# x1 transposes and router products in the values' PSUM bank, value chunks at steps 0 and 1

## The chip, the core and the metric

The kernel runs on one core of a Trainium2 chip. The metric is the device time of one execution, in microseconds. Five engines work side by side, each through its own instructions in program order: TensorE (PE in the rows; its weight loads PEld), VectorE (DVE), ScalarE (ACT), GpSimd (POOL) and SyncE (SP), which here only starts transfers. They wait for one another by semaphores.

## What is computed

One layer over 32 sequences of 256 tokens with 128 features: attention with 16 heads, a layer norm, then a mixture of 8 experts of which each token uses 2, and a second layer norm.

```python
q = einsum('qdh,bcd->bhcq', Q, x) * sq       # k and v in the same way
att = where(causal, einsum('bhcq,bhCq->bhcC', q, k) / 64, -inf)
y = einsum('bhcC,bhCv->bhcv', softmax(att), v)
z = einsum('dvh,bhcv->bcd', W, y) * const
x1 = layernorm(x + z)
top_w, top_idx = top_k(softmax(x1 @ Wg), 2)  # weights normalised to sum 1
ffn = sum over the 2 experts of w_e * (silu(x1 @ W1_e) * (x1 @ W3_e)) @ W2_e
out = layernorm(x1 + ffn)
```

## The kernel before

Attention and routing come first (to about 1108 us), then the experts, then the last sums and norms. The change lies in the attention phase.

The attention phase is a hand-written software pipeline of steps. One step serves one pair of heads of one batch: 8 pairs a batch, 32 batches. The loop body (trip) has 16 steps, k = 0 to 15, for two batches. The first and the last of the 16 trips are written out, the 14 between run in a loop. `hp = k % 8` is the place in the batch. `At` (L324) tells each engine what belongs to a step, and offsets say which pair: `at.pair(-4)` is the pair of four steps ago.

TensorE's order in a step (`step` at the end of its program): wait until ScalarE has copied q and k of this pair out of the bank T (`qk_ready`); `aux`, the extra work of the step; `scores` of this pair; `transpose_p` of the pair three steps back; `aux_gone`, a wait until what `aux` left in T is copied out; `project`, q and k of the next pair into T; `values` of the pair four steps back into Y; at hp 4 `mix`, the output product into Z. T is a PSUM bank of its own; Y and Z are the halves of one other bank, YZ.

`aux` (L1232) holds, all in T: at hp 0 the two transposes of the normed x1 of the batch two back, at hp 1 its router logits, at hp 2, 3, 5 and 6 a quarter of this batch's values (`v_chunk`: three matmuls of 512 columns; the table is `V_AT`), and once a trip, at k = 12, the running counts of the routing (`ASSIGN`).

ScalarE's order: the exponentials of the pair before, first head; at k = 11 the exponential of the difference of the two best logits (L761, `egap`), which waits for VectorE; `y_copy` of Y (L703); `aux_copy` (x1T L710, logits L715, a value chunk L695); the exponentials of the second head (L731); `qk_copy` (L682).

VectorE's order: mask and maximum of this pair's scores (L922), two copies of transposed p (L855) with the inverse sums between; at k = 9 `choose_first`, at k = 10 `choose_second` (best and second expert of the 512 tokens of the two batches, a chain of small instructions ending in the gap, L976), at k = 12 the places in the lists. In the last trip parts of the expert table stand ahead of the maxima of steps 1 to 4. GpSimd scales p (L552), norms x1 at hp 5 and 6 and scatters list entries from k = 12 on.

How the waits count: `y_done` counts finished `values`, and `y_copy` and VectorE's copy of p read it; `x1T_evac` and `lg_ready` count the copies of x1T and logits; `v_evac` those of chunks.

Of the kernel before, what the change touches and what calls it, by code (L numbers as in the profile page):

```python
# [11 lines left out]
ACT = mybir.ActivationFunctionType  # L12
AX = mybir.AxisListType

P = 128
# [16 lines left out]
def layer_phase(nc, ctx, keep, xT, x, wq, wk, wv, wz, wg, w1, w3, w2, x1_half, slot_list, y, out):  # L32
# [8 lines left out]
    NB, C, D = x.shape  # L41
    N = NB * C
    E = wg.shape[1]
# [3 lines left out]
    NP = H // 2  # L47
    CHOOSE, ASSIGN, SCATTER = NP + 1, NP + 4, NP + 4
    VC = 4
    V_AT = {2: 0, 3: 1, 5: 2, 6: 3}  # L50
    SCATTERS = [(0, 4), (4, 5), (5, 6), (6, 8)]
    PB = 4
    TC = C // P
# [38 lines left out]
    x1_cur = [sb(f"x1_cur{i}", [P, TC, D]) for i in range(2)]  # L92
    x1T_sb = sb("x1T_sb", [P, C])
    wg_sb = sb("wg_sb", [P, E])
    lg = sb("lg", [P, GROUPS // 2, E])
# [55 lines left out]
    wg2_sb = sb("wg2_sb", [P, E])  # L151
    eps = sb("eps", [P, TC])
    ident = keep["ident"]
# [3 lines left out]
    T = ctx.enter_context(nc.psum_tensor("psT", [P, 512], F32))  # L157
    PT = ctx.enter_context(nc.psum_tensor("psPT", [P, 1024], F32))
    YZ = ctx.enter_context(nc.psum_tensor("psYZ", [P, 512], F32))
    Y, Z = YZ[:, 0:C], YZ[:, C:C + TC * D]  # L160
# [29 lines left out]
    y_done = sem("y_done")  # L190
# [119 lines left out]
    def wait(eng, s, count):  # L310

        if not isinstance(count, int) or count > 0:
            eng.wait_ge(s, count)
# [9 lines left out]
    class At:  # L323
# [18 lines left out]

        def v_piece(self):

            return V_AT.get(self.hp) if self.has_batch(0) else None

        def has_route(self, hp):

# [142 lines left out]
    def _(pool):  # L491
# [101 lines left out]
        def step(at):  # L593
            if at.hp == 6 and at.has_batch(-1):
                j = at.bpar(-1)
                b = at.batch(-1)

                if not (at.first and at.kb < 3):
                    wait(pool, x1_stored[j], at.i * 16 + ((at.kb - 1) // 2) * 16)
                    wait(pool, x1T_done, b - 1)  # L600
                pool.wait_ge(cen_done, b + 1)
                pool.wait_ge(half_done, b + 1)
                nc.gpsimd.tensor_tensor(x1_cur[j][:], x1_cen[j][:], rstd_half[j][:].unsqueeze(2).to_broadcast([P, TC, D]),
                                        ALU.mult).then_inc(x1_ready, 1)
            if at.has(-1):
                scale(at)
            if at.last and at.k == NP:
                pool.wait_ge(slots_landed[0], 16)
                for j in range(2):
                    pool.wait_ge(x1_stored[j], 16 * (LAST - 1))  # L610
            if at.last and NP <= at.k < NP + G:
                gather(at.k - NP)
            if at.first:
                split_piece(at.k)
            if at.has_route(CHOOSE + 1):
                advance(at.trip())
            if at.k % (2 * NP) >= SCATTER and at.has_route(at.k % (2 * NP)):
                for g in range(*SCATTERS[at.k % (2 * NP) - SCATTER]):
                    scatter(at.trip(), g)
            if at.hp == NP - 1 and at.has_batch(2):  # L620
                split(at.batch(2), at.bpar(2), (at.i + (at.kb + 2) // 2) * 16 + 16)

            if at.hp == 5 and at.has_batch(-1):
                j = at.bpar(-1)
                b = at.batch(-1)
                wait(pool, stats_done, b + 1)
                nc.gpsimd.tensor_tensor(veps[j][:], mv[j][:, :, 1], eps[:], ALU.add).then_inc(veps_done, 1)
                pool.wait_ge(veps_done, b + 1)
                nc.gpsimd.tensor_tensor(rstd[j][:], veps[j][:], neghalf[:], ALU.pow).then_inc(rstd_done, 1)
                pool.wait_ge(rstd_done, b + 1)  # L630
                nc.gpsimd.tensor_tensor(rstd_half[j][:], rstd[j][:], half[:], ALU.mult).then_inc(half_done, 1)
                nc.gpsimd.tensor_tensor(x1_cen[j][:], r_sb[j][:], mv[j][:, :, 0:1].to_broadcast([P, TC, D]),
                                        ALU.subtract).then_inc(cen_done, 1)
# [39 lines left out]
    def _(act):  # L673
# [31 lines left out]
        def aux_copy(at):  # L705

            if at.hp == 0 and at.has_batch(-2):
                act.wait_ge(x1T_done, at.batch(-1))
                wait(act, logits_done, at.batch(-2))
                nc.scalar.activation(x1T_sb[:], T[:, 0:C], ACT.Copy).then_inc(x1T_evac, 1)  # L710
            if at.hp == 1 and at.has_batch(-2):
                b, jt = at.batch(-2), at.bpar(-2) * TC
                act.wait_ge(logits_done, b + 1)
                wait(act, onehot_ready, at.batch_trip(-2))
                nc.scalar.activation(lg[:, jt:jt + TC], T[:, 0:TC * E].rearrange("p (t e) -> p t e", e=E), ACT.Copy).then_inc(lg_ready, 1)  # L715
            if at.v_piece() is not None:
                v_copy(at.batch(0), at.bpar(0), at.v_piece())
            if at.has_route(ASSIGN):
                act.wait_ge(prefix_done, at.trip() + 1)
                wait(act, place_ready, at.trip())  # L720
                nc.scalar.activation(counts_sb[:], T[:, 0:(GROUPS + 1) * E], ACT.Copy).then_inc(prefix_evac, 1)
# [432 lines left out]
    def _(pe):  # L1154
# [37 lines left out]
        def values(at, off):  # L1192

            n = at.pair(off)
            j = at.par(off)
            hp = at.hp_of(off)
            b_off = (at.k + off) // NP - at.kb
            b = at.batch(b_off)
            jb = at.bpar(b_off)
            if hp % 4 == 0:  # L1200
                pe.wait_ge(v_evac, b * VC + (hp // 2 + 2))
            wait(pe, y_evac, n)
            if hp == 1:
                wait(pe, r_ready, b)
            pe.wait_ge(pT_evac, n * 2 + 2)
            for t in range(TC):
                for h in range(2):
                    cols = slice((2 * hp + h) * HD, (2 * hp + h + 1) * HD)
                    keys = pT_sb[j][:, h * PH + t * C:h * PH + t * C + C - t * P]
                    last = nc.tensor.matmul(Y[h * HD:h * HD + HD, t * P:C], v_sb[jb][:, t, cols], keys,  # L1210
                                            start=(t == 0), stop=(t == TC - 1))
            last.then_inc(y_done, 1)

        def mix(at):

# [15 lines left out]
        def aux(at):  # L1231

            if at.hp == 0 and at.has_batch(-2):
                pe.wait_ge(x1_ready, at.batch(-1))
                wait(pe, lg_ready, at.batch(-2))
                j = at.bpar(-2)
                for t in range(TC):
                    last = nc.tensor.transpose(T[:, t * P:t * P + P], x1_cur[j][:, t], ident[:])
                last.then_inc(x1T_done, 1)
            if at.hp == 1 and at.has_batch(-2):  # L1240
                pe.wait_ge(x1T_evac, at.batch(-1))
                for t in range(TC):
                    last = nc.tensor.matmul(T[:, t * E:t * E + E], x1T_sb[:, t * P:t * P + P], wg2_sb[:], start=True, stop=True)
                last.then_inc(logits_done, 1)
            if at.v_piece() is not None:
                v_chunk(at.batch(0), at.bpar(0), at.v_piece())
            if at.has_route(ASSIGN):
                pe.wait_ge(onehot_ready, at.trip() + 1)
                oh = onehot_b[:].rearrange("p t c e -> p (t c) e")
                nc.tensor.matmul(T[:, 0:GROUPS * E], tri[:], oh.rearrange("p g e -> p (g e)"), start=True, stop=False,  # L1250
                                 skip_group_check=True)

                nc.tensor.matmul(T[:, 0:GROUPS * E].rearrange("p (t c e) -> p t c e", c=2, e=E)[:, :, 1], ones_b[:],
                                 onehot_b[:, :, 0], start=False, stop=False, skip_group_check=True)
                for t in range(GROUPS // 2):
                    after = T[:, (2 * t + 2) * E:(GROUPS + 1) * E].rearrange("p (g e) -> p g e", e=E)
                    last = nc.tensor.matmul(after, ones_b[:], either_b[:, t:t + 1].to_broadcast([P, GROUPS - 2 * t - 1, E]),
                                            start=False, stop=(t == GROUPS // 2 - 1), skip_group_check=True)
                last.then_inc(prefix_done, 1)

        def aux_gone(at):

            if at.hp == 0 and at.has_batch(-2):
                pe.wait_ge(x1T_evac, at.batch(-1))
            if at.hp == 1 and at.has_batch(-2):
                pe.wait_ge(lg_ready, at.batch(-1))
            if at.v_piece() is not None:
                pe.wait_ge(v_evac, at.batch(0) * VC + (at.v_piece() + 1))
            if at.has_route(ASSIGN):
                pe.wait_ge(prefix_evac, at.trip() + 1)  # L1270
# [188 lines left out]
```

## Time and profile before

| | |
|---|---|
| median of 3 runs | 1542.04 us (1543.64, 1537.5, 1542.04) |
| profiled execution | 1539.58 us |
| its span, first to last instruction | 1537.8 us |
| TensorE busy | 1437.3 us (93%) |
| VectorE, ScalarE, GpSimd busy | 60%, 59%, 66% |
| mean granted TensorE clock | 0.98 |

The page gives one profiled execution: the busy time of each engine, its course over the span in 40 slices, and the costliest groups of instructions. Times in the timelines are from the start of the span. Where an instruction waited, its row ends with the idle time before it and what released it. A matmul's duration overlaps the next one's, so the distance between two starts is what a group costs.

### The profile page before, as it was taken

The numbers are of one execution on the slowest core, as the hardware profiler recorded it, in microseconds if no ns is written. First come the engines' busy times: TensorE is split into PE (matmuls) and PEld (weight loads), VectorE is DVE, ScalarE is ACT, GpSimd is POOL, SyncE is SP. The second block draws the span as 40 slices with busy tenths as digits, with TensorE's granted clock in tenths as the row PEclk, the third lists the DMA queues.
The fourth block names the chain that finished last, engine by engine and source line by source line (L and its number), as shares of the span: only waits on it lengthen the run. The fifth ranks groups of instructions, "written<-read, shape, count | busy, mean of one in ns | idle before, by whom it ended". The sixth has DMA issues, their size and how long they took to land. (4 is left out here: it accounts for less than half of the span.)

```text
span 1537.8 us, 40637 instructions
## 1 busy us (share of the span) xinstructions
PE 1437.3 (93%) x11029; PEld 1168.8 (76%) x11029; DVE 924.1 (60%) x4139; ACT 908.0 (59%) x3152; POOL 1014.1 (66%) x1694
## 2 busy tenths in 40 slices
PE   6999999999999999999999999999999999999950
PEld 4877777877777777777777787777778888888840
DVE  4657666576666666675766666677746444444445
ACT  6876666666666666666666666666632222224437
POOL 6866575666667575666667575666767777777742
PEclk9999999999999999999999999999999999999985
DMA  7100000000000000000000000000234545431236
GB/s 237 29 19 12 11 11 10 11 11 16 17 11 11 11 11 11 11 11 21 11 11 11 10 11 11 11 11 16 56 106 155 158 138 159 163 107 53 53 133 218
DMA packets 68711, 80.10 MB, mean 52 GB/s; under 512 B 29696, under 2 KB 55424, under 8 KB 65376
## 3 DMA queue, kind: packets, MB, share of 16 engines
q1 hardware_dynamic: 54304, 55.80, 11.5%
q0 software_dynamic: 13120, 18.72, 4.6%
q10 hardware_dynamic: 1152, 4.19, 0.7%
q14 instruction: 101, 0.83, 0.2%
q8 instruction: 34, 0.56, 0.2%
HBM read 34.22 MB, written 18.23 MB: 34 GB/s over the span
## 5 line engine op out<-in xcount | busy, mean ns | idle before, releaser
L552 POOL TENSOR_TENSOR p_all<-p_all,rinv 128x256 f32<-128x256 f32 (+1 forms) x1024 | 485.4, 505 | 318.9 <-DVE rinv L848 317.9
L922 DVE CUSTOM_DVE_ANT_0 psS<-psS,mask 128x256 f32<-128x256 f32 (+1 forms) x1024 | 335.7, 390 | 264.6 <-issue 182.1
L731 ACT ACTIVATE p_all<-psS,nmax 128x256 f32<-128x256 f32 (+1 forms) x1024 | 422.6, 426 | 3.1 <-DVE nmax L922 3.0
L682 ACT ACTIVATE qk_sb<-psT 128x512 f32<-128x512 f32 x256 | 152.9, 597 | 219.2 <-PE psT L1166 218.3
L855 DVE COPY pT_all<-psPT 128x384 f32<-128x384 f32 x512 | 276.1, 544 | 6.2 <-PE psPT L1189 6.2
L1178 PE MATMUL psS<-qk_sb 64*128 64x256 f32 (+1 forms) x2048 | 237.9, 350 | 5.6 <-ACT qk_sb L682 1.6
L1178 PEld LDWEIGHTS psS<-qk_sb 64*128 64x128 f32 x2048 | 181.1, 187 | 78.6 <-ACT p_all L731 34.4
L1189 PE MATMUL psPT<-ident,p_all 128*128 128x128 f32 x1536 | 226.1, 283 | 5.6 <-POOL p_all L552 4.2
L1210 PE MATMUL psYZ<-pT_all,v_sb 128*64 128x256 f32 (+1 forms) x2048 | 224.3, 340 | 0.5 <-ACT yT_sb L703 0.5
L731 ACT ACTIVATION_READ_ACCUMULATOR p_all<-psS,nmax 128x1 f32 x1024 | 218.3, 213 | 0.0
L1189 PEld LDWEIGHTS psPT<-ident,p_all 128*128 128x128 f32 x1536 | 164.1, 141 | 38.6 <-issue 5.7
L1164 PE MATMUL psT<-xT_hi,w_qkv 128*128 128x256 f32 x512 | 166.2, 325 | 21.5 <-POOL xT_lo L561 11.5
L1210 PEld LDWEIGHTS psYZ<-pT_all,v_sb 128*64 128x64 f32 x2048 | 124.7, 136 | 73.0 <-issue 1.6
L748 ACT ACTIVATE w_raw<-psS 128x512 f32<-128x512 f32 x135 | 80.5, 596 | 167.9 <-PE psS L1294 167.1
L580 POOL DMA_INDIRECT y<-pT_all,slots x135 | 132.0, 977 | 50.8 <-issue 37.2
L703 ACT ACTIVATE yT_sb<-psYZ 128x256 f32<-128x256 f32 x256 | 99.5, 388 | 109.7 <-PE psYZ L1219 99.3
L541 POOL DMA_INDIRECT slot_list<-entry,slot_u x128 | 127.1, 993 | 51.5 <-issue 27.5
L566 POOL DMA_INDIRECT xg<-x_half,slots x135 | 130.0, 963 | 40.3 <-issue 39.1
L1166 PE MATMUL psT<-xT_hi,w_qkv 128*128 128x256 f32 x512 | 145.1, 283 | 0.0
L1165 PE MATMUL psT<-xT_lo,w_qkv 128*128 128x256 f32 x512 | 144.9, 283 | 0.0
L922 DVE DVE_READ_ACCUMULATOR2_ANT nmax<- 128x1 f32 x1024 | 144.6, 141 | 0.0
L892 DVE TENSOR_TENSOR w_raw<-psS,w_raw 128x512 f32<-128x512 f32 x100 | 69.2, 692 | 117.4 <-ACT w_raw L748 115.0
(181 smaller groups left out, 2396.6 us busy)
## 6 DMA issues: line engine op xcount, KB each, us to landing
w_qkv<-f_up SPq DMA_DIRECT2D x25, 1024.0 KB
xT_raw<-in_xT SPq DMA_DIRECT2D x32, 128.0 KB, 2.2
x_res<-in_x SPq DMA_DIRECT2D x32, 128.0 KB, 2.5
w_raw<-in_w SPq DMA_DIRECT2D x16, 256.0 KB, 5.9
x_half<-x_cur SPq DMA_DIRECT2D x32, 128.0 KB, 1.9
p_all<-y SPq DMA_DIRECT2D x8, 512.0 KB, 5.9
v_sb<-y SPq DMA_DIRECT2D x8, 512.0 KB, 6.2
out<-yT_sb ACTq DMA_DIRECT2D x8, 512.0 KB, 4.6
```

The source lines that it names most:

```text
L552: last = nc.gpsimd.tensor_tensor(p[:, h, o:o + w], p[:, h, o:o + w], rinv[j][:, h, c:c + 1].to_broadcast([P, w]), ALU.mult)
L580: nc.gpsimd.indirect_dma_start(out=y, out_offset=bass.IndirectOffsetOnAxis(ap=slots[:, t, 1:2], axis=0), in_=rows_sb[:, t % YR], in_offset ...
L682: nc.scalar.activation(qk_sb[at.par(off)][:], T[:], ACT.Copy).then_inc(qk_ready, 1)
L731: nc.scalar.activation(p_sb[at.par(-1, PB)][:, h * PH + o:h * PH + o + w], S[j][:, h * BANK + o:h * BANK + o + w], ACT.Exp, bias=nmax[j][: ...
L855: nc.vector.tensor_copy(pT_sb[at.par(off)][:, h * PH:h * PH + PH], PT[:, h * BANK:h * BANK + PH]).then_inc(pT_evac, 1)
L922: nc.vector.tensor_tensor_reduce(out=s_ap, in0=s_ap, in1=mask[:, 2 * P - w:], scale=1.0, scalar=3.0e38, op0=ALU.add, op1=ALU.min, accum_ou ...
L1164: nc.tensor.matmul(out, hi[:, cols], xT_hi[j][:], start=True, stop=False)
L1165: nc.tensor.matmul(out, hi[:, cols], xT_lo[j][:], start=False, stop=False)
L1166: last = nc.tensor.matmul(out, lo[:, cols], xT_hi[j][:], start=False, stop=True)
L1178: last = nc.tensor.matmul(S[j][:, h * BANK + o:h * BANK + o + w], qk_sb[j][rows, q0:q0 + P], qk_sb[j][rows, C:C + w], start=True, stop=True)
L1189: last = nc.tensor.transpose(PT[:, h * BANK + oT:h * BANK + oT + P], p[:, h * PH + o:h * PH + o + P], ident[:])
L1210: last = nc.tensor.matmul(Y[h * HD:h * HD + HD, t * P:C], v_sb[jb][:, t, cols], keys, start=(t == 0), stop=(t == TC - 1))
```

## The change

In every batch but those of the first trip and the drain at the end (`turns`), the x1 transposes and the router products are written into Z, beside Y, instead of T, at the same steps (hp 0 and 1). The value chunks 0 and 1 move from hp 2 and 3 to hp 0 and 1, directly behind them; chunks 2 and 3 stay at hp 5 and 6. The first batch of all keeps the old table (`V_FIRST`).

Since Y and Z share a bank, the order is kept by three edits of waits. `values` of the step before doesn't count `y_done` any more; the transposes or router products that follow it in the next step count it, so that ScalarE's copies of Y and Z begin when both are written. `values` of steps hp 0 and 1 waits for the copy of x1T or of the logits. `aux_gone` waits for the chunk alone. GpSimd's wait before it overwrites x1 is on the copy of x1T instead of on the transposes.

```diff
-    V_AT = {2: 0, 3: 1, 5: 2, 6: 3}
+    V_FIRST = {2: 0, 3: 1, 5: 2, 6: 3}
+    V_AT = {0: 0, 1: 1, 5: 2, 6: 3}
...
         def v_piece(self):
-            return V_AT.get(self.hp) if self.has_batch(0) else None
+            at = V_FIRST if self.first and self.kb == 0 else V_AT
+            return at.get(self.hp) if self.has_batch(0) else None
+
+        def turns(self, off=0):
+            k = self.k + off
+            return k % NP in (0, 1) and k < DRAIN + NP and not (self.first and k < 2 * NP)
...
-                    wait(pool, x1T_done, b - 1)
+                    wait(pool, x1T_evac, b - 1)
...
         def aux_copy(at):
             if at.hp == 0 and at.has_batch(-2):
-                act.wait_ge(x1T_done, at.batch(-1))
-                wait(act, logits_done, at.batch(-2))
-                nc.scalar.activation(x1T_sb[:], T[:, 0:C], ACT.Copy).then_inc(x1T_evac, 1)
+                if at.turns():
+                    act.wait_ge(y_done, at.pair(-4))
+                else:
+                    act.wait_ge(x1T_done, 1)
+                nc.scalar.activation(x1T_sb[:], Z if at.turns() else T[:, 0:C], ACT.Copy).then_inc(x1T_evac, 1)
...
-                act.wait_ge(logits_done, b + 1)
+                if at.turns():
+                    act.wait_ge(y_done, at.pair(-4))
+                else:
+                    act.wait_ge(logits_done, 1)
...
         def values(at, off):
...
+            if at.turns():
+                pe.wait_ge(*((x1T_evac, at.batch(-1)) if at.hp == 0 else (lg_ready, at.batch(-1))))
             pe.wait_ge(pT_evac, n * 2 + 2)
...
-            last.then_inc(y_done, 1)
+            if not at.turns(1):
+                last.then_inc(y_done, 1)
...
         def aux(at):
...
+                bank = Z if at.turns() else T
                 for t in range(TC):
-                    last = nc.tensor.transpose(T[:, t * P:t * P + P], x1_cur[j][:, t], ident[:])
-                last.then_inc(x1T_done, 1)
+                    last = nc.tensor.transpose(bank[:, t * P:t * P + P], x1_cur[j][:, t], ident[:])
+                last.then_inc(y_done if at.turns() else x1T_done, 1)
...
         def aux_gone(at):
-            if at.hp == 0 and at.has_batch(-2):
-                pe.wait_ge(x1T_evac, at.batch(-1))
-            if at.hp == 1 and at.has_batch(-2):
-                pe.wait_ge(lg_ready, at.batch(-1))
             if at.v_piece() is not None:
                 pe.wait_ge(v_evac, at.batch(0) * VC + (at.v_piece() + 1))
```

The router products change their bank and their count in the same way as the transposes.

## Rows read from the trace of the kernel before

**Rows 1.** The page, parts 1 and 2: busy time; granted TensorE clock in 40 slices.

```profile
PE 1437.3 (93%) x11029; PEld 1168.8 (76%) x11029; DVE 924.1 (60%) x4139; ACT 908.0 (59%) x3152; POOL 1014.1 (66%) x1694
...
PEclk9999999999999999999999999999999999999985
```

**Rows 2.** Table of waits: engine, line, awaited; total us, times, longest us.

```profile
ACT egap L761 <- DVE gap L976: 23.4, 15, 1.6
...
PEld psT L1164 <- ACT v_sb L695: 13.7, 16, 0.9
```

**Rows 3.** Timeline of TensorE, steps 8 to 12: start us, duration us, instructions, idle before.

```profile
522.60 0.44 PE L1238 MATMUL psT<-ident,x_cur 128*128 128x128 f32 x2
522.97 0.92 PE L1178 MATMUL psS<-qk_sb 64*128 64x256 f32 x8
523.82 0.87 PE L1189 MATMUL psPT<-ident,p_all 128*128 128x128 f32 x6
524.45 0.36 PE L1164 MATMUL psT<-xT_hi,w_qkv 128*128 128x256 f32 x1
...
526.14 0.61 PE L1243 MATMUL psT<-wg_sb,x1T_sb 128*128 128x8 f32 x4
526.68 0.92 PE L1178 MATMUL psS<-qk_sb 64*128 64x256 f32 x8
...
529.85 0.50 PE L1227 MATMUL psT<-w_qkv,xT_hi 128*128 128x512 f32 x1
...
530.74 0.92 PE L1178 MATMUL psS<-qk_sb 64*128 64x256 f32 x8
...
533.91 0.50 PE L1227 MATMUL psT<-w_qkv,xT_hi 128*128 128x512 f32 x1
...
537.21 0.38 PE L1164 MATMUL psT<-xT_hi,w_qkv 128*128 128x256 f32 x1 [0.68 <-ACT v_sb L695]
...
538.11 0.87 PE L1210 MATMUL psYZ<-pT_all,v_sb 128*64 128x256 f32 x8
538.92 0.20 PE L1250 MATMUL psT<-onehot_b,tri 128*128 128x64 bf16 x1
```

**Rows 4.** Timeline of VectorE, steps 9 to 11, same columns.

```profile
527.75 0.43 DVE L922 CUSTOM_DVE_ANT_0 psS<-psS,mask 128x256 f32<-128x256 f32 x1 [1.33 <-issue]
...
531.37 0.32 DVE L967 SCALAR_TENSOR_TENSOR lg<-onehot,lg 128x32 f32<-128x32 f32 x1
...
531.96 0.43 DVE L922 CUSTOM_DVE_ANT_0 psS<-psS,mask 128x256 f32<-128x256 f32 x1 [0.27 <-DVE lg L967]
...
536.01 0.15 DVE L976 TENSOR_TENSOR gap<-top 128x4 f32<-128x4 f32 x1
```

**Rows 5.** Timeline of ScalarE, steps 8 and 11.

```profile
523.76 0.40 ACT L710 ACTIVATE x1T_sb<-psT 128x256 f32<-128x256 f32 x1
...
536.19 0.20 ACT L761 ACTIVATE egap<-gap 128x4 f32<-128x4 f32 x1 [1.57 <-DVE gap L976]
...
536.56 0.59 ACT L695 ACTIVATE v_sb<-psT 128x512 f32<-128x512 f32 x1
537.04 0.48 ACT L731 ACTIVATE p_all<-psS,nmax 128x256 f32<-128x256 f32 x1
...
537.74 0.22 ACT L731 ACTIVATION_READ_ACCUMULATOR p_all<-psS,nmax 128x1 f32 x1
538.22 0.60 ACT L682 ACTIVATE qk_sb<-psT 128x512 f32<-128x512 f32 x1 [0.26 <-PE psT L1166]
```

**Rows 6.** Timeline of TensorE: a chunk behind the output product; steps 14 to 15.

```profile
511.17 0.48 PE L1227 MATMUL psT<-w_qkv,xT_hi 128*128 128x512 f32 x1
...
553.23 0.87 PE L1210 MATMUL psYZ<-pT_all,v_sb 128*64 128x256 f32 x8
554.18 0.92 PE L1178 MATMUL psS<-qk_sb 64*128 64x256 f32 x8
```

**Rows 7.** Timeline of TensorE, last trip, step 4.

```profile
1057.44 1.07 PE L1189 MATMUL psPT<-ident,p_all 128*128 128x128 f32 x6 [1.00 <-DVE pT_all L855]
```

More of the change, by code:

```diff
@@ L707, in aux_copy @@
             if at.hp == 0 and at.has_batch(-2):
-                act.wait_ge(x1T_done, at.batch(-1))
-                wait(act, logits_done, at.batch(-2))
-                nc.scalar.activation(x1T_sb[:], T[:, 0:C], ACT.Copy).then_inc(x1T_evac, 1)
+                if at.turns():
[3 more added lines that the diff above has]
+                nc.scalar.activation(x1T_sb[:], Z if at.turns() else T[:, 0:C], ACT.Copy).then_inc(x1T_evac, 1)
             if at.hp == 1 and at.has_batch(-2):
                 b, jt = at.batch(-2), at.bpar(-2) * TC
-                act.wait_ge(logits_done, b + 1)
+                if at.turns():
+                    act.wait_ge(y_done, at.pair(-4))
+                else:
+                    act.wait_ge(logits_done, 1)
                 wait(act, onehot_ready, at.batch_trip(-2))
-                nc.scalar.activation(lg[:, jt:jt + TC], T[:, 0:TC * E].rearrange("p (t e) -> p t e", e=E), ACT.Copy).then_inc(lg_ready, 1)
+                nc.scalar.activation(lg[:, jt:jt + TC], (Z if at.turns() else T)[:, 0:TC * E].rearrange("p (t e) -> p t e", e=E), ACT.Copy).then_inc(lg_ready, 1)
             if at.v_piece() is not None:
@@ L1236, in aux @@
                 j = at.bpar(-2)
+                bank = Z if at.turns() else T
                 for t in range(TC):
-                    last = nc.tensor.transpose(T[:, t * P:t * P + P], x1_cur[j][:, t], ident[:])
-                last.then_inc(x1T_done, 1)
+                    last = nc.tensor.transpose(bank[:, t * P:t * P + P], x1_cur[j][:, t], ident[:])
+                last.then_inc(y_done if at.turns() else x1T_done, 1)
             if at.hp == 1 and at.has_batch(-2):
                 pe.wait_ge(x1T_evac, at.batch(-1))
+                bank = Z if at.turns() else T
                 for t in range(TC):
-                    last = nc.tensor.matmul(T[:, t * E:t * E + E], x1T_sb[:, t * P:t * P + P], wg2_sb[:], start=True, stop=True)
-                last.then_inc(logits_done, 1)
+                    last = nc.tensor.matmul(bank[:, t * E:t * E + E], x1T_sb[:, t * P:t * P + P], wg2_sb[:], start=True, stop=True)
+                last.then_inc(y_done if at.turns() else logits_done, 1)
             if at.v_piece() is not None:
```

## The prediction

> **What bounds the kernel now.** I read the page first: TensorE is busy 93% of the span and its granted clock stays in the top tenth (2.4 GHz level) through the attention phase [rows 1]. Then the timeline of TensorE over one trip of the loop: its groups follow one another without a hole, so in this phase a step lasts as long as its matmuls, and work that TensorE neither gains nor loses is worth nothing. I number the 16 steps of a trip 0 to 15 (the second batch's steps are 8 to 15) and measure from the first matmul of step 8, at 522.60 in the trip shown. The reader should see the step's pieces: two transposes of x1 before the scores cost 0.37 us (522.60 to 522.97), the router products 0.54, a value chunk 0.89, and from the scores to the next step's first matmul it is 3.17 each time [rows 3].
>
> One hole stands out. In step 11 the projection starts with 0.68 us of idle behind the copy of a value chunk [rows 3], and the table of waits has it 16 times over the run, 0.9 us at most [rows 2]. Step 11 starts at 533.91, and with 0.89 + 3.17 it would end at 537.97; it ends at 538.92, so the hole costs 0.95. The timeline of ScalarE gives the reason: before that copy it stood waiting for the gap of the two best logits, 1.6 us in each of 15 trips [rows 2], because the copy of y, the chunk's copy and two exponentials are queued behind the exponential of the gap [rows 5]. The gap comes from VectorE, where the two halves of the expert choice follow the steps 9 and 10: from the mask-and-maximum of step 9 (527.75) to the gap (536.01) VectorE pauses only once, 0.27 us, for the scores of step 10 [rows 4]. So what ends last in step 11 is a chain that **starts at the scores of step 9** and runs through VectorE and then ScalarE.
>
> **The change, part by part.** *Removed:* the chunk copy of step 11 and the wait for it, and the waits on the copies of x1T and logits before the projection of steps 0, 1, 8 and 9; none of the latter holds TensorE in the rows (scores to next step 3.17, as elsewhere), so they are worth nothing. *Moved:* two chunks per batch from steps 2 and 3 (10 and 11) to 0 and 1 (8 and 9). TensorE's own work is the same: 2 x 0.89 less there, 2 x 0.89 more here. In front of the scores the order now is x1T, chunk, scores.
>
> *The chain of the second batch (steps 8 to 12).* Step 9 now starts at 0.37 + 0.89 + 3.17 = 4.43 and its scores at 4.43 + 0.54 + 0.89 = 5.86; before it was 526.68 - 522.60 = 4.08. The scores of step 9 are 1.78 us later. VectorE begins its maximum 1.07 after them (526.68 to 527.75), at 6.93, and ends the first half of the choice 3.62 + 0.32 = 3.94 later, at 10.87 [rows 4]. The scores of step 10 come at 4.43 + 4.60 + 0.14 = 9.17 (the 0.14 is explained below) and are over 0.85 later, so VectorE no longer waits for them: its 0.27 of slack is used up and it goes straight on. From the maximum of step 10 to the exponential of the gap it is 536.19 - 531.96 = 4.23, which gives 15.10. Then ScalarE: 0.37 (536.19 to 536.56) to the end of its turn for y, no chunk copy any more (0.48 saved, 536.56 to 537.04), the exponentials of 537.04 to 537.96 (0.92; the next instruction may start before the last read ends, so 0.80 is the lower bound), the copy of q and k 0.60, and 0.10 from its end (538.82) to TensorE's step 12 at 538.92 [rows 3, 5]. That is 1.87 to 1.99, and step 12 starts at 16.97 to 17.09, where it started at 16.32 before. **The old hole of 0.95 goes and a new one of about 1.35 (17.0 less the 15.65 that the matmuls alone need: 9.17 + 3.17 + 0.14 + 3.17) takes its place: +0.65 to +0.77 a trip, I take 0.70.** Queued behind it on TensorE is first the values product of step 11, which waits for the copy of y, and then everything from step 12 on. TensorE does not get this back, since from step 12 on it is the bound again.
>
> *The steps that lose their chunk.* Where a step begins with the scores, the time from the values product to them is 0.95 inside the loop (553.23 to 554.18), while the routing product follows the values after 0.81 (538.11 to 538.92) [rows 3, 6]. Steps 2 and 3 now begin with the scores: +0.14 each; what follows step 3 began with the scores before too. In the second batch this hides below the chain, in the first batch it counts: 0.28 a trip; the bounds are 0, should the difference come from something else in those steps, and 0.30.
>
> *Cover in steps 0, 1, 8 and 9.* ScalarE now copies y, x1T or logits, and a chunk. The x1T copy starts 1.16 after the step's start and takes 0.40 [rows 5]; the chunk is done at 0.37 + 0.89 = 1.26, its copy then needs 0.60 and is over by about 2.2, while the projection that waits for it comes behind the scores (0.85) and the transposes of p (0.63) at 2.74 [rows 3]. The 0.5 of slack hides it; without it each 0.1 would cost 60 x 0.1 = 6 us. The copy of y now waits for the transposes too, since they end the count that it waits for: they are over 0.44 after the step's start [rows 3], and ScalarE comes to it one copy ahead of x1T's, at about 0.9. The router products take 0.54 and the copy of y comes as early as 0.6 there, so up to 0.1 of the slack may go, which I cost at nothing. The added wait of the values product, on the x1T or logits copy, is met some 2 us before it is read. No transfer is issued by any moved instruction; the DMA queues, SP and GpSimd keep their order. GpSimd's changed wait is on a copy six steps back. A chunk directly behind a small product isn't in the trace; the nearest is the chunk behind the output product, whose first matmul shows 0.48 against 0.50 elsewhere [rows 3, 6], so at most 0.02 x 60 = 1 us less; I take 0.
>
> *First and last trip.* The first trip routes nothing and moves chunks between steps that are otherwise alike: 0. The last trip has table work on VectorE in front of the maxima of steps 1 to 4; there TensorE waits 1.00 us for VectorE's copy of p in step 4 [rows 7], so a shift of the early scores goes through: between 0.28 and 1.78 less the 0.27 of slack that VectorE had in the like place [rows 4], 1.5; I take 1.3, nearer to the upper end, since the chain already binds in that row. In its second half 0.70. Behind the loop the x1T and router products change their bank only: at most their 0.9 once, I take 0.
>
> *The sum:* 14 trips x (0.70 + 0.28) = 13.7, and 1.3 + 0.7 = 2.0 for the last: **+15.7 us**. The profiled execution took 1539.6 (span 1537.8 and 1.8 around it), which gives 1555.3. The three runs have a mean of 1541.1 and a median of 1542.0; I put the forecast on their mean: **1557**.
>
> The Trainium skill speaks for the change. Trace Analysis, section Optimization Strategy, says that a gap that repeats on the engine that should be saturated can mean too little PSUM, and section Optimizing Tensor Performance wants independent matmul groups rotated through banks, so that one's evacuation runs beside the next one's matmuls. The trace agrees that the gap repeats (15 trips), but it shows the copy late because ScalarE waited for VectorE, not for lack of a bank. By the rule alone the 0.95 would go 15 times, 14 us; by the rows the time grows by 15.7.
>
> **The rivals.**
> *The hole goes and nothing takes its place* (not slower). Then step 12 starts when the matmuls allow, at 15.65: 0.67 less, against 0.28 more in the first batch: 14 x (-0.39) - 0.67 + 0.3 = -6, 1535. It decides on how much later the scores of step 9 are: at some 0.8 us of shift the trip would be as long as before (1.78 less the 17.0 - 16.32 and the 0.28), and below some 0.4 the chain is hidden. Against it: the two chunks stand ahead of those scores in program order, on an engine without holes, which is 1.78. The Trainium skill's rules above (Trace Analysis) would give this result.
> *Half a chain.* VectorE or ScalarE makes up part of the shift by an overlap that these rows don't show, or the 0.14 doesn't appear: each 0.1 a trip is 1.5 us, and with half of the 0.98 it is +7, 1548; a smaller rest is within 1541 to 1548.
> *The full steps are too full.* ScalarE gets behind in steps 0, 1, 8 and 9 and TensorE waits for the chunk's copy. It needs more than the 0.5 of slack; 0.25 in 60 steps is 15 more: 1571. Against it: in step 10 the copies of y and of a chunk, 0.89 behind the step's start, leave no hole [rows 3].
>
> **How the numbers follow.** Forecast 73%, half a chain 12%, nothing in its place 7%, too full 8%. The range leaves out the last two and the lower half of the second: 1546 to 1564, the top from 0.77 and 0.30 for 0.70 and 0.28 (1.4 us), 1.5 for 1.3 in the last trip and the 3 us by which the runs differ. A measurement of this kernel tells 0.5% (7.7 us) from no change: faster 0.07, same 0.10, slower 0.83.
>
> **What would show it.** Right: the trip is 69.6 us long instead of 68.6; the wait for the chunk copy of line 695 is gone from TensorE; in step 11 the values product waits for the copy of y, and step 12 for the copy of q and k; ScalarE waits longer for the gap than 1.6 us; VectorE goes from the first half of the choice to the maximum without idle; steps 3 and 4 begin 0.95 after the values. Wrong: steps 11 and 12 without holes, or holes in front of the projections of steps 0, 1, 8 and 9.

## The result and the profile after

The changed kernel takes 1548.96 us in the median of 10 runs (1544.48 to 1550.62), the kernel before 1541.92 beside it. The ratio is 1.0051, with a 95% interval of 1.0039 to 1.0064: slower by half a percent, 7 to 8 us. The profiled execution has a span of 1547.1 us.

From the page after: span, busy time by engine, granted TensorE clock in 40 slices. The lines answer to [rows 1].

```profile
span 1547.1 us, 40622 instructions
...
PE 1430.3 (92%) x11029; PEld 1170.8 (76%) x11029; DVE 923.3 (60%) x4139; ACT 905.5 (59%) x3152; POOL 1014.0 (66%) x1694
...
PEclk9999999999999999999999999999999999999985
```

TensorE is busy 7 us less (1437.3 before) in a span that is 9.3 longer, at the same clock: it waits more. (The busy sum by itself explains nothing here: the first experiment below that moves chunks, in the first batch alone, has 1431.2 us and no loss.) The table of waits after (engine, line, awaited; total us, times, longest us) says where.

```profile
ACT egap L773 <- DVE gap L988: 34.5, 15, 2.3
...
PEld psYZ L1224 <- ACT yT_sb L710: 18.4, 16, 1.2
...
PE psYZ L1224 <- ACT yT_sb L710: 14.9, 16, 1.0
...
PEld psT L1267 <- ACT qk_sb L689: 9.9, 15, 0.7
...
PE psT L1267 <- ACT qk_sb L689: 6.3, 15, 0.4
```

The wait for the chunk copy that stood in [rows 2] is gone. In its place TensorE waits in every routing trip twice: the values product of step 11 for the copy of y (1.0 us at most as matmul, 1.2 as weight load), and the routing product of step 12 for the copy of q and k (0.4). And ScalarE waits 2.3 us for the gap instead of 1.6 [rows 2].

The timeline of TensorE after, steps 8 to 12 of one trip. Step 8 starts at 527.79; the lines answer to [rows 3].

```profile
527.79 0.44 PE L1254 MATMUL psYZ<-ident,x_cur 128*128 128x128 f32 x2
527.98 0.48 PE L1242 MATMUL psT<-w_qkv,xT_hi 128*128 128x512 f32 x1
...
528.86 0.92 PE L1190 MATMUL psS<-qk_sb 64*128 64x256 f32 x8
...
532.03 0.61 PE L1260 MATMUL psYZ<-wg_sb,x1T_sb 128*128 128x8 f32 x4
532.50 0.48 PE L1242 MATMUL psT<-w_qkv,xT_hi 128*128 128x512 f32 x1
...
533.37 0.92 PE L1190 MATMUL psS<-qk_sb 64*128 64x256 f32 x8
...
543.40 0.87 PE L1224 MATMUL psYZ<-pT_all,v_sb 128*64 128x256 f32 x8 [0.96 <-ACT yT_sb L710]
544.70 0.20 PE L1267 MATMUL psT<-onehot_b,tri 128*128 128x64 bf16 x1 [0.42 <-ACT qk_sb L689]
```

The same steps on VectorE, beside [rows 4]:

```profile
534.44 0.43 DVE L934 CUSTOM_DVE_ANT_0 psS<-psS,mask 128x256 f32<-128x256 f32 x1 [2.13 <-issue]
...
538.06 0.32 DVE L979 SCALAR_TENSOR_TENSOR lg<-onehot,lg 128x32 f32<-128x32 f32 x1
538.65 0.43 DVE L934 CUSTOM_DVE_ANT_0 psS<-psS,mask 128x256 f32<-128x256 f32 x1 [0.27 <-DVE lg L979]
...
542.69 0.15 DVE L988 TENSOR_TENSOR gap<-top 128x4 f32<-128x4 f32 x1
```

And on ScalarE, beside [rows 5]:

```profile
542.88 0.21 ACT L773 ACTIVATE egap<-gap 128x4 f32<-128x4 f32 x1 [2.31 <-DVE gap L988]
...
544.04 0.60 ACT L689 ACTIVATE qk_sb<-psT 128x512 f32<-128x512 f32 x1
```

From step 8 to step 12 it is now 544.70 - 527.79 = 16.91 us, where it was 538.92 - 522.60 = 16.32 [rows 3]. Measured from the start of step 8, the scores of step 9 come at 5.58 (4.08 before), the maximum of step 9 at 6.65 (5.15), the gap at 14.90 (13.41), its exponential at 15.09 (13.59). Each is 1.49 or 1.50 later: the delay of the scores passes through VectorE undiminished. In the same way step 0 to step 8 takes 33.78 us (494.01 to 527.79) against 33.76 (488.84 to 522.60), and a trip 69.26 against 68.63.

### The profile page after: what moved, and what is told of

Read it like the earlier page. It is cut to its first block, busy times and chain, and to the rows that moved or that the text cites. A ratio compares the mean times of both kernels' runs of the same rounds, so it can differ in the third digit from the quotient of the medians.

```text
span 1547.1 us, 40622 instructions
## 1 busy us (share of the span) xinstructions
PE 1430.3 (92%) x11029; PEld 1170.8 (76%) x11029; DVE 923.3 (60%) x4139; ACT 905.5 (59%) x3152; POOL 1014.0 (66%) x1694
## 4 chain that ended last, share of the span: by engine, by line
PE 65%; POOL 12%; issue 9%; DVE 8%; ACT 3%; DMA 2%; DVEq 1%; SPq 0%; ACTq 0%; POOLq 0%
PE psS L1190 12%; PE psPT L1201 11%; PE psYZ L1224 10%; PE psYZ L1234 8%; POOL xg L573 5%; POOL y L587 5%; PE psT L1176 3%; PE psT L1177 3%; PE psT L1178 3%; PE psT L1242 2%; DVE pT_all L867 2%; PE psT L1244 2%; PE psT L1243 2%; PE psS L1336 1%; DVE psS L934 1%
## 5 line engine op out<-in xcount | busy, mean ns | idle before, releaser
L1190 PEld LDWEIGHTS psS<-qk_sb 64*128 64x128 f32 x2048 | 186.2, 187 | 88.6 <-issue 53.7
```

The source lines that it names most:

```text
L1190: last = nc.tensor.matmul(S[j][:, h * BANK + o:h * BANK + o + w], qk_sb[j][rows, q0:q0 + P], qk_sb[j][rows, C:C + w], start=True, stop=True)
```

## The experiments

All are read by the same two distances on TensorE, which hardly vary between the trips of a loop: behind its first trip by some 0.01 to 0.06 us, and the whole trip by up to 0.1 in the changed kernel with the gap last. The exception is one trip (two with the bank alone) in four of the eight traces, whose steps 0 to 8 take 0.3 to 0.6 us longer; the table leaves these out.

| kernel | step 0 to 8 | step 8 to 12 | trip | median | ratio to before (95%) |
|---|---|---|---|---|---|
| before | 33.76 | 16.32 | 68.63 | 1541.92 | |
| changed | 33.78 | 16.91 | 69.26 | 1548.96 | 1.0051 (1.0039 to 1.0064) |
| bank alone | 33.76 | 16.32 | 68.64 | 1539.79 | 0.9997 (0.9984 to 1.001) |
| chunks moved in the first batch | 33.78 | 16.32 | 68.67 | 1541.34 | 1.0004 (0.9994 to 1.0015) |
| chunks moved in the second batch | 33.76 | 16.91 | 69.24 | 1549.39 | 1.0057 (1.0035 to 1.0078) |
| changed, gap last | 33.82 | 15.38 | 68.35 | 1535.08 | 0.9971 (0.9959 to 0.9983) |
| before, gap last | 33.74 | 15.39 | 67.69 | 1526.11 | 0.9905 (0.9889 to 0.992) |
| one chunk at step 8, one at step 10 | 33.76 | 16.12 | 68.44 | 1538.38 | 0.9983 (0.9973 to 0.9994) |

The first four were run beside a kernel before of 1540.13 us, the last two beside one of 1540.70. The theory is the prediction's: the chunks ahead of the scores of step 9 delay the choice of experts on VectorE, and through the gap on ScalarE step 12. The rivals are the shared bank, fuller steps in both batches, and VectorE as the pace of those steps.

### The bank alone

```diff
-    V_AT = {0: 0, 1: 1, 5: 2, 6: 3}
+    V_AT = V_FIRST
```

> The changed kernel with the chunks back at hp 2, 3, 5 and 6 everywhere: only the bank of the transposes and router products, and the waits that go with it, are changed. My theory (the loss comes from the chunks standing ahead of the scores of steps 8 and 9, so that the choice of experts on VectorE and the gap on ScalarE come later): a trip as in the kernel before, 68.6 us, the hole in step 11 as before (0.95), time within 2 us of the kernel before (1542). Rival (the shared bank costs: the copy of y waits for the transposes, the values wait for the copies): the trip stays near the changed kernel's 69.3 us, time near 1549.

Measured: 1539.79 us, ratio 0.9997, trip 68.64. The old hole is back, as the table of waits of this kernel shows:

```profile
ACT egap L773 <- DVE gap L988: 23.4, 15, 1.6
...
PEld psT L1176 <- ACT v_sb L702: 13.6, 15, 0.9
```

The shared bank, the copy of y that waits for the transposes, and the values that wait for the copies of x1T and logits cost nothing that can be measured. The rival falls.

### The chunks moved in one batch

First in the first batch of a trip alone:

```diff
-            at = V_FIRST if self.first and self.kb == 0 else V_AT
+            at = V_FIRST if self.first or self.kb == 1 else V_AT
```

> The changed kernel with chunks 0 and 1 moved in the first batch of a trip alone (steps 0 and 1); in the second they stay at steps 10 and 11. My theory: steps 0 to 7 as in the changed kernel (33.78 us, 0.02 more than before: what the joins save, the steps that begin with the scores cost), steps 8 to 15 as before (34.88 us), trip 68.65 us, time within 2 us of the kernel before. Rival (the change costs the same in both batches, by fuller steps or the shared bank): 0.3 us a trip more, 4 us more in all.

Measured: 1541.34 us, ratio 1.0004, trip 68.67; step 0 to 8 takes 33.78, as in the changed kernel. Step 11 on TensorE (projection, then step 12) has its old hole:

```profile
470.06 0.38 PE L1176 MATMUL psT<-xT_hi,w_qkv 128*128 128x256 f32 x1 [0.68 <-ACT v_sb L702]
...
471.78 0.20 PE L1267 MATMUL psT<-onehot_b,tri 128*128 128x64 bf16 x1
```

Then in the second alone:

```diff
-            at = V_FIRST if self.first and self.kb == 0 else V_AT
+            at = V_FIRST if self.kb == 0 else V_AT
```

> The changed kernel with chunks 0 and 1 moved in the second batch alone (steps 8 and 9). My theory: the whole loss is here: step 8 to step 12 takes 16.9 us against 16.32 before, trip 69.2 us, time 6 to 9 us above the kernel before (1549). Rival (the cost is the same in both batches): 0.3 us a trip, 4 us in all.

Measured: 1549.39 us, ratio 1.0057, trip 69.24. The values of step 11 and step 12 wait exactly as in the changed kernel:

```profile
476.26 0.87 PE L1224 MATMUL psYZ<-pT_all,v_sb 128*64 128x256 f32 x8 [0.96 <-ACT yT_sb L710]
477.55 0.20 PE L1267 MATMUL psT<-onehot_b,tri 128*128 128x64 bf16 x1 [0.42 <-ACT qk_sb L689]
```

The whole loss is in the second batch, the one with the choice of experts behind it. Steps 0 and 1 are as full as 8 and 9, and the first batch takes only 0.02 us longer: that rival falls too.

### The gap's exponential moved behind the copy of q and k

```diff
         def step(at):
             if at.has(-1):
                 exps(at, 0)
-            if at.has_route(CHOOSE + 2):
-                act.wait_ge(gap_ready, at.trip() + 1)
-                wait(act, entry_ready, at.trip())
-                nc.scalar.activation(egap[:], gap[:], ACT.Exp).then_inc(egap_ready, 1)
...
             if at.has(1):
                 qk_copy(at, 1)
+            if at.has_route(CHOOSE + 2):
+                act.wait_ge(gap_ready, at.trip() + 1)
+                wait(act, entry_ready, at.trip())
+                nc.scalar.activation(egap[:], gap[:], ACT.Exp).then_inc(egap_ready, 1)
```

> The changed kernel with the exponential of the gap moved on ScalarE from the head of step 11 behind the copy of q and k of the same step, so that nothing of step 11 is queued behind VectorE's choice. My theory: the holes in front of the values of step 11 and in front of step 12 go; step 8 to step 12 takes 15.5 to 16.0 us instead of 16.91 (the late maximum of step 11 and copies of p on VectorE may hold the transposes of step 12 by some 0.3 to 0.5), 13 to 20 us less than the changed kernel: 1529 to 1536. Rival (VectorE itself sets the pace of steps 9 to 12 through the maxima and the copies of p, whatever is queued on ScalarE): no gain, about 1549.

Measured: 1535.08 us, ratio 0.9971. Both holes are gone, and step 8 to 12 takes 15.38, a little less than the 15.5 to 16.0 expected, since the lateness of VectorE comes to bear only behind the start of step 12. On TensorE, the values of step 11 are followed at once by step 12; there a new wait stands, in front of the transposes of p:

```profile
465.66 0.87 PE L1224 MATMUL psYZ<-pT_all,v_sb 128*64 128x256 f32 x8
466.46 0.20 PE L1267 MATMUL psT<-onehot_b,tri 128*128 128x64 bf16 x1
...
466.70 0.92 PE L1190 MATMUL psS<-qk_sb 64*128 64x256 f32 x8
467.96 1.07 PE L1201 MATMUL psPT<-ident,p_all 128*128 128x128 f32 x6 [0.33 <-DVE pT_all L867]
```

VectorE ends the gap at 466.14, half a microsecond before TensorE starts the scores of step 12, and only then comes to the maximum of step 11 and the two copies of p:

```profile
465.99 0.15 DVE L988 TENSOR_TENSOR gap<-top 128x4 f32<-128x4 f32 x1
466.06 0.42 DVE L934 CUSTOM_DVE_ANT_0 psS<-psS,mask 128x256 f32<-128x256 f32 x1
...
467.28 0.55 DVE L867 COPY pT_all<-psPT 128x384 f32<-128x384 f32 x1
...
467.82 0.53 DVE L867 COPY pT_all<-psPT 128x384 f32<-128x384 f32 x1
```

The first copy ends at 467.83, and TensorE's transposes start 0.13 behind it; the second runs from 467.82 to 468.35, and the six transposes take 1.07 us, where they take 0.87 without a wait [rows 3]. Step 12 takes 7.60 instead of 7.0, so 0.6 of the 1.53 that step 8 to 12 gains is lost again. The theory holds, and the rival has a part in it that I had put at 0.3 to 0.5: with the queue on ScalarE gone, VectorE's lateness is what remains of the moved chunks, and it costs 0.6 a trip.

The same edit on the kernel before, with chunks and bank as they were:

> The kernel before with the exponential of the gap moved on ScalarE behind the copy of q and k of step 11; chunks and banks as in the kernel before. My theory (the hole of step 11 is the queue behind the gap on ScalarE, not a lack of a free bank): the hole goes, step 8 to step 12 takes 15.37 us instead of 16.32, and step 12 keeps its 7.0, since the scores of step 9 come early and VectorE's copies of p are done in time; a trip is 67.7 us, 14 us less in all: 1526. Rival (the chunk in T is what holds the projection of step 11, so it needs the move to another bank or step): the hole stays, about 1540.

Measured: 1526.11 us, ratio 0.9905 (0.9889 to 0.992). In step 11, with the chunk still at its head, TensorE runs through (chunk, projection, values, step 12):

```profile
464.00 0.50 PE L1227 MATMUL psT<-w_qkv,xT_hi 128*128 128x512 f32 x1
...
466.38 0.36 PE L1164 MATMUL psT<-xT_hi,w_qkv 128*128 128x256 f32 x1
...
467.27 0.87 PE L1210 MATMUL psYZ<-pT_all,v_sb 128*64 128x256 f32 x8
468.07 0.20 PE L1250 MATMUL psT<-onehot_b,tri 128*128 128x64 bf16 x1
```

and ScalarE takes the copy of y and the chunk as they come, with the gap's exponential last:

```profile
464.59 0.39 ACT L703 ACTIVATE yT_sb<-psYZ 128x256 f32<-128x256 f32 x1
465.00 0.60 ACT L695 ACTIVATE v_sb<-psT 128x512 f32<-128x512 f32 x1
...
467.37 0.60 ACT L682 ACTIVATE qk_sb<-psT 128x512 f32<-128x512 f32 x1 [0.97 <-PE psT L1166]
467.87 0.20 ACT L768 ACTIVATE egap<-gap 128x4 f32<-128x4 f32 x1
```

The hole of the kernel before was not a lack of a free bank: with the same bank, the same chunk and the same step it goes when nothing is queued behind the gap. Step 12 keeps its 7.0, since the scores of step 9 come early. This kernel beats the kernel before by 1% and the changed one by 1.5%, by the ratios of the table.

### One chunk at step 8, one at step 10

```diff
-    V_AT = {0: 0, 1: 1, 5: 2, 6: 3}
+    V_AT = {0: 0, 2: 1, 5: 2, 6: 3}
-            at = V_FIRST if self.first and self.kb == 0 else V_AT
+            at = V_FIRST if self.kb == 0 else V_AT
```

> The changed kernel, in the second batch alone with one chunk at step 8 and the other at step 10; the first batch as before. The scores of step 9 come 0.70 us later than in the kernel before instead of 1.50, and step 11 has no chunk. My theory (the gap follows the scores of step 9 one to one, and step 12 follows the gap's exponential by 1.82): step 8 to step 12 takes 16.1 us, against 16.32 before and 16.91 in the changed kernel; a trip is 68.4 us, about 3 us less than the kernel before: 1537. Rival (the loss needs both chunks, or comes from the steps that begin with the scores): 15.3 to 15.4 us, 14 us less than the kernel before.

Measured: 1538.38 us, ratio 0.9983. TensorE's step 8, the scores of step 9, the values of step 11, step 12:

```profile
454.62 0.44 PE L1254 MATMUL psYZ<-ident,x_cur 128*128 128x128 f32 x2
...
459.40 0.92 PE L1190 MATMUL psS<-qk_sb 64*128 64x256 f32 x8
...
469.44 0.87 PE L1224 MATMUL psYZ<-pT_all,v_sb 128*64 128x256 f32 x8 [0.22 <-ACT yT_sb L710]
470.74 0.20 PE L1267 MATMUL psT<-onehot_b,tri 128*128 128x64 bf16 x1 [0.42 <-ACT qk_sb L689]
```

and ScalarE's exponential of the gap and copy of q and k:

```profile
468.91 0.21 ACT L773 ACTIVATE egap<-gap 128x4 f32<-128x4 f32 x1 [1.56 <-DVE gap L988]
...
470.08 0.60 ACT L689 ACTIVATE qk_sb<-psT 128x512 f32<-128x512 f32 x1
```

The scores of step 9 come at 4.78, 0.70 later than before; the exponential of the gap at 14.29, 0.70 later than the 13.59 before; step 12 at 16.12, 1.83 behind it. With the 1.50 and 15.09 of the changed kernel this makes three points of a chain that passes a delay on one to one. Since step 11 has lost its chunk, this delay is still smaller than what the chunk had cost, and the kernel is a little faster than before; with two chunks it is slower. The rival, for which 15.3 to 15.4 was expected, falls.

## Why the prediction was right, and where its sizes were off

**The direction and the place were right.** The new holes stand where the prediction put them, in front of the values of step 11 and of step 12, with the waits it named, and the experiments confirm the links: the four that undo or divide the change show that the delay begins at the scores of step 9 and passes through VectorE's gap to step 12, and the two with the gap last show ScalarE's queue. The step 12 that was worked out (16.97 to 17.09) came at 16.91. Two signs did not come as said: a trip is 69.26 us long and not 69.6, and VectorE keeps its idle time ahead of the maximum. The time lies in the range, but 7 to 8 us up and not 15.7; that it does is luck in part, for the range reached down to 1546 to take in the upper half of the rival "half a chain", whose reasons were others. The sum was 14 trips of 0.70 + 0.28, and 2.0; the traces show 14 of 0.59 + 0.02, and 0.44.

**The term that failed is the join of a small product and a chunk.** The prediction said that a chunk behind the transposes or the router products costs at most 0.02 us less than alone, and for the chunk itself that is so (0.88 and 0.87 for 0.89). But it kept the prices of the small products in front of it, and these fall. The trace after shows 0.19 from the transposes to the chunk (527.79 to 527.98), where the transposes had cost 0.37 ahead of the scores [rows 3], and 0.47 for the router products (532.03 to 532.50) where it was 0.54. Together the two joined steps save 0.28 us in the second batch and 0.31 in the first. I had read 0.37 as the price of two transposes; it was the price of two transposes in front of scores. It isn't the bank: with the bank alone changed, the transposes ahead of the scores cost 0.36 to 0.37 in the loop, as before. Why a chunk can follow them sooner isn't shown.

**The steps that lose their chunk** cost a little more than said. TensorE from step 1 to 2, before:

```profile
495.29 0.87 PE L1210 MATMUL psYZ<-pT_all,v_sb 128*64 128x256 f32 x8
496.12 0.50 PE L1227 MATMUL psT<-w_qkv,xT_hi 128*128 128x512 f32 x1
```

and after:

```profile
501.95 0.87 PE L1224 MATMUL psYZ<-pT_all,v_sb 128*64 128x256 f32 x8
502.97 0.92 PE L1190 MATMUL psS<-qk_sb 64*128 64x256 f32 x8 [0.15 <-issue]
```

That is 1.02 for 0.83, 0.19 more, and step 3 adds 0.15: 0.34 for the 0.28 of the prediction. Less the 0.31 of the joins, the first batch comes out at 0.03, beside 0.02 measured. The experiment with the first batch alone has the same 33.78, so this balance is shown; why 1.02 and not 0.95 isn't.

**In the second batch two errors cancel.** By the joins, the scores of step 9 come at 5.58 and not at 5.86. But the 0.27 that I took for VectorE's slack [rows 4] is none: after the change the scores of step 10 start 1.96 us ahead of the maximum (538.65), against 1.22 before (530.74 and 531.96):

```profile
536.69 0.92 PE L1190 MATMUL psS<-qk_sb 64*128 64x256 f32 x8
```

and the idle time between the first half of the choice and that maximum is 0.27 again. It belongs to the chain, and the row had said so: what it names as awaited is VectorE's own last instruction of that half (`lg`), not the scores. In the kernel VectorE waits there for its own result, and behind the second half, where it doesn't, the next maximum follows the gap without idle time (542.69 and 542.76 after); that this wait is what takes the 0.27 was not tried. So nothing is used up, and the 1.50 arrives in full. ScalarE's end is 1.82 long (542.88 to 544.70), just under the 1.87 to 1.99 of the prediction, which is why 0.59 came for 0.70.

**The last trip.** 1.3 us were forecast for its first half, 0.02 came (36.19 us before, 36.21 after). What holds VectorE there doesn't start at the scores. The first part of the running sums is a copy of 8 values; before and after:

```profile
1046.56 3.58 DVE L1008 COPY upto<-quads 128x8 f32<-128x8 f32 x1
```

```profile
1057.64 2.45 DVE L1020 COPY upto<-quads 128x8 f32<-128x8 f32 x1
```

The trip's step 0 starts on TensorE at 1038.68 before; after:

```profile
1048.62 0.41 PE L1254 MATMUL psYZ<-ident,x_cur 128*128 128x128 f32 x2 [0.56 <-issue]
```

In both the copy ends 11.46 to 11.47 us behind that start, and so it does in all six experiments (11.46 to 11.50), whether VectorE begins it at 7.9 or at 9.0. So something in this place that the moved chunk doesn't delay seems to hold the copy, and the delay is swallowed. I took TensorE's wait in step 4 [rows 7] for the end of a chain that begins at the scores; by these traces it begins no earlier than at the end of this copy. What holds the copy wasn't tried.

**The rest.** 14 x 0.61 + 0.44 is 9.0 us in the attention phase. The medians differ by 7.0, and the interval of the ratio reaches from 6.0 to 9.9 us, so the sum fits. Single spans are too coarse to settle the rest: step 5 of the first batch begins between 31.3 and 36.2 us in the eight traces, and what follows the last trip takes 426.2 to 430.8 us, both in no order with the edits (429.1 before and 428.0 after).

**The rivals.** "Nothing in its place" didn't come: it would have needed less than 0.4 us of shift, and even 0.70, with one chunk at step 8, leaves holes of 0.22 and 0.42. "Too full" is refuted by the first batch: its steps 0 and 1 are as full and lose nothing. The time landed where "half a chain" had put it, but not by its mechanism: VectorE made up nothing, ScalarE's end was only 0.05 to 0.17 shorter, and the steps without a chunk cost all of theirs. Of the 6.7 us between the sum and the traces (15.7 less 9.0), the first batch, where the joins pay for the steps without a chunk, makes 3.6, the last trip 1.6, and ScalarE's shorter end in the second batch 1.5. The Trainium skill (Perfetto Trace Analysis, section Optimization Strategy) says that a repeated gap can mean too little PSUM. That was not what this gap meant: it goes without another bank, by the order on ScalarE alone (1526.11 us), and stays when the transposes and router products get another bank (1539.79). Another bank for the chunk itself, whose copy TensorE awaited, wasn't tried.

## What to carry to other kernels

The row of a gap on the busy engine names the instruction that it awaited last, but the cause can stand further ahead in that instruction's queue: here one small exponential at the head of ScalarE's step, itself waiting for VectorE, held up the copies of y, of a chunk and of q and k behind it. Before work is moved away from a gap, ask what it is moved in front of, and which other engine's chain starts there; and try first whether the instruction that waits can be placed last, which here was worth 1%. The price of a group of matmuls read as a distance between two starts holds for the neighbour it was read with.

## What the runs showed of the hardware

- Two fp32 transposes of 128 columns cost TensorE 0.37 us ahead of the scores and 0.19 ahead of a chunk of three matmuls of 512 columns, from start to start; the four small router products 0.54 and 0.47.
- Inside the loop, a step that begins with the scores starts 0.95 us after the values product (step 2: 1.02), one that begins with a chunk, the transposes or the router products 0.80 (a chunk at step 2: 0.83; the transposes at the turn of the loop: 0.93). In the written-out last trip, behind its first step, both are 0.80 to 0.85. What makes the difference was not tried.
- Between the end of the first half of the choice and the next maximum VectorE is idle for 0.27 us, whether the scores started 1.22 or 1.96 us ahead; behind the second half there is no such idle time.
- A copy of 8 values on VectorE took 3.58 us before and 2.45 after in the last trip, and ended 11.46 to 11.50 us behind the trip's start in all eight traces; the cause is open.
